# Low-rank adapters of gate and up in 64-row halves of the array, and up moved behind the gate

### What is the reference?

```python
def lora_add(base, inp, A, B):
    Ab = A[layer_idx][lora_indices]
    Bb = B[layer_idx][lora_indices]
    t = jnp.einsum('bri,bni->bnr', Ab, inp)
    return base + jnp.einsum('bor,bnr->bno', Bb, t) * SCALE
gate = lora_add(jnp.einsum('bnh,fh->bnf', x, W_gate), x, A_gate, B_gate)
up = lora_add(jnp.einsum('bnh,fh->bnf', x, W_up), x, A_up, B_up)
act = jax.nn.silu(gate) * up
down = lora_add(jnp.einsum('bnf,hf->bnh', act, W_down), act, A_down, B_down)
```

### What does the change do?

The adapters of gate and up become one function that runs behind both products. A group of 256 tokens is cut in halves of 128 tokens, whose non-zero rank values lie in rows 0 to 63 and 64 to 127. In a first phase gate takes the first half of each group with the upper 64 rows while up takes the second half with the lower 64, matmul by matmul in turn; in a second phase they change places. Between the phases TensorE waits for its own first phase. The up products move from behind the down products of the unit before to right behind the gate's, and the transposes come last.

```diff
+        half_done = sem("half_done")
...
-            def up_or_gate(u, j, part, c, dst, done):
+            def up_or_gate(j, part, c, dst):
 
-                par, slot = j // 4 % 2, j % 2
+                par = j // 4 % 2
                 for k in range(KH):
                     at = slice(FW_AT[part] + k * P, FW_AT[part] + (k + 1) * P)
                     three(pe, dst[:, :], fw_hi[par][:, at], fw_lo[par][:, at],
                           hx_hi_at(c, k), hx_lo_at(c, k), k == 0, False)
-                if part == 0:
-                    pe.wait_ge(lbl_done, u + 1)
-                for g in range(GPC):
-                    at = col(GPC * c + g, GT)
-                    mm = three(pe, dst[:, col(g, GT)], lb_hi[:, slot, g, col(part)],
-                               lb_lo[:, slot, g, col(part)], rk_hi[:, part, at], rk_lo[:, part, at],
-                               False, g == GPC - 1)
-                mm.then_inc(done, 1)
+
+            def adapters(u, j, c):
+
+                slot = j % 2
+                pe.wait_ge(lbl_done, u + 1)
+                for phase in range(2):
+                    if phase:
+                        pe.wait_ge(half_done, 2 * u + 2)
+                    for g in range(GPC):
+                        for w, x, last in ((lb_hi, rk_hi, False), (lb_hi, rk_lo, False), (lb_lo, rk_hi, g == GPC - 1)):
+                            for part, dst, done in ((0, bank_q, fg_done), (1, bank_k, fu_done)):
+                                t = (phase + part) % 2
+                                rows = slice(t * P // 2, (t + 1) * P // 2)
+                                at, tok = col(GPC * g + t), slice((TPC * c + GPC * g + t) * P, (TPC * c + GPC * g + t + 1) * P)
+                                mm = pe.matmul(dst[:, at], w[rows, slot, g, col(part)], x[rows, part, tok],
+                                               start=False, stop=last and phase == 1)
+                                if last:
+                                    mm.then_inc(done if phase else half_done, 1)
...
                     wait(pe, fg_sil, u)
-                    up_or_gate(u, u, 0, c, bank_q, fg_done)
+                    up_or_gate(u, 0, c, bank_q)
+                    if c == 0:
+                        pe.wait_ge(fl_done, FP * f + 2)
+                    wait(pe, fact_done, u)
+                    up_or_gate(u, 1, c, bank_k)
+                    adapters(u, u, c)
                 if u > 0:
                     down_ranks(u - 1, u - 1)
                     downs()
-                if front:
-                    if u < FUNITS - 1:
-                        transpose_la(u + 1, (u + 1) % 2, (u + 1) // 2 + 1)
-                    if c == 0:
-                        pe.wait_ge(fl_done, FP * f + 2)
-                    wait(pe, fact_done, u)
-                    up_or_gate(u, u, 1, c, bank_k, fu_done)
+                if front and u < FUNITS - 1:
+                    transpose_la(u + 1, (u + 1) % 2, (u + 1) // 2 + 1)
```

### What did one profiled run look like?

One profiled execution on the slowest core, in us unless ns is written; L12 is line 12 of the kernel. 1 busy time (PEld: TensorE's weight loads), 2 busy tenths in 40 slices (PEclk: granted clock), 3 DMA queues, 4 the chain that ended last, 5 costly groups with the idle time before them and its releaser, 6 DMA issues.

```text
span 2395.9 us, 41459 instructions
## 1 busy us (share of the span) xinstructions
PE 2363.7 (99%) x16350; PEld 2002.2 (84%) x16350; DVE 1438.3 (60%) x2051; ACT 1127.1 (47%) x1921; POOL 733.9 (31%) x797
## 2 busy tenths in 40 slices
PE   8999999999999999999999999999999999999998
PEld 6888888888888887788888888888887888888887
DVE  5556555656555567756565556565556656555558
ACT  5645555555545455645455555555554322222224
POOL 5323232333323232323232323333234421111111
PEclk9999999999999999999999999999999999999999
DMA  3211111111211121311111111112114121121122
GB/s 134 89 38 61 50 47 48 47 56 39 74 49 47 47 73 56 123 42 56 38 58 54 47 47 47 56 39 70 52 39 166 55 75 57 52 62 52 52 71 79
DMA packets 98216, 146.39 MB, mean 61 GB/s; under 512 B 6768, under 2 KB 76272, under 8 KB 97136
## 3 DMA queue, kind: packets, MB, share of 16 engines
q1 hardware_dynamic: 90096, 119.93, 15.2%
q0 software_dynamic: 7936, 23.86, 3.3%
HBM read 135.38 MB, written 8.39 MB: 60 GB/s over the span
## 4 chain that ended last, share of the span: by engine, by line
PE 92%; DVE 4%; ACT 2%; issue 2%; DMA 0%; POOL 0%; DVEq 0%; ACTq 0%; SPq 0%
PE bank L387 27%; PE bank L389 27%; PE bank L388 27%; PE bank L757 5%; PE bank L743 2%; PE bank L875 1%; DVE s_lo L1380 1%; PE bank L994 1%; PE bank L992 1%; DVE t L1429 0%; DVE tg L1407 0%; ACT go_hi L1082 0%; PE bank L848 0%; PE bank L974 0%; DVE t_lo L1361 0%
## 5 line engine op out<-in xcount | busy, mean ns | idle before, releaser
L387 PE MATMUL bank<-t_hi,s_hi 128*128 128x512 f32 x1330 | 536.2, 403 | 4.2 <-DVE tg L1407 2.3
L388 PE MATMUL bank<-t_lo,s_hi 128*128 128x512 f32 x1330 | 520.3, 391 | 0.0
L389 PE MATMUL bank<-t_hi,s_lo 128*128 128x512 f32 x1330 | 520.0, 391 | 0.0
L1380 DVE TENSOR_TENSOR s_lo<-raw,s_hi 128x512 fp32r<-128x512 f32 x381 | 324.1, 866 | 101.4 <-ACT s_hi L1032 100.5
L536 POOL TENSOR_TENSOR sq_acc<-sq_acc,sq 128x512 f32<-128x512 f32 x124 | 162.1, 1308 | 592.6 <-ACT sq L1070 592.6
L1050 ACT ACTIVATE snap<-bank 128x512 f32<-128x512 f32 x381 | 225.5, 596 | 196.3 <-PE bank L389 194.1
L1449 DVE TENSOR_TENSOR acc<-acc,bank 128x512 f32<-128x512 f32 x240 | 164.9, 687 | 229.4 <-PE bank L389 229.2
L387 PEld LDWEIGHTS bank<-t_hi,s_hi 128*128 128x128 f32 x1330 | 250.3, 188 | 56.0 <-issue 4.0
L389 PEld LDWEIGHTS bank<-t_hi,s_lo 128*128 128x128 f32 x1330 | 249.9, 188 | 53.5
L388 PEld LDWEIGHTS bank<-t_lo,s_hi 128*128 128x128 f32 x1330 | 250.4, 188 | 46.8 <-issue 0.2
L520 POOL TENSOR_TENSOR raw<-raw 128x256 f32<-128x256 f32 x127 | 99.8, 786 | 595.1 <-DMA raw<-set_w_dram 595.1
(11 more groups left out here) (156 smaller groups left out, 4387.9 us busy)
## 6 DMA issues: line engine op xcount, KB each, us to landing
raw<-set_w_dram SPq DMA_DIRECT2D x127, 512.0 KB, 3.8
raw_o<-out_w_dram SPq DMA_DIRECT2D x32, 512.0 KB, 4.4
fraw<-ffn_w_dram SPq DMA_DIRECT2D x33, 256.0 KB, 2.7
mb<-misc_dram SPq DMA_DIRECT2D x32, 129.0 KB, 4.1
acc<-x_tok_dram SPq DMA_DIRECT2D x4, 1024.0 KB, 5.8
xst<-x_t_dram SPq DMA_DIRECT2D x4, 1024.0 KB, 11.4
out_dram<-res SPq DMA_DIRECT2D x16, 256.0 KB, 2.0
h_spill_dram<-hst SPq DMA_DIRECT2D x4, 512.0 KB, 4.0
```

Of the source, the lines that this page charges most:

```text
L387: pe.matmul(dst, w_h, x_h, start=first, stop=False, skip_group_check=open_bank)
L388: pe.matmul(dst, w_h, x_l, start=False, stop=False, skip_group_check=open_bank)
L389: return pe.matmul(dst, w_l, x_h, start=False, stop=last, skip_group_check=open_bank)
L1380: dve.tensor_tensor(s_lo[:, w % 2, GROUPS[g], :], raw[:, w % 2, GROUPS[g], :], s_hi[:, w % 2, GROUPS[g], :].bitcast(F32), ALU.subtract).th ...
```

### How fast was the old version?

| what | value |
|---|---|
| time, median of three | 2397.47 us |
| profiled execution, its own time | 2397.66 us |
| its span | 2395.9 us |
| TensorE busy | 2363.7 us (99%) |
| TensorE weight loads busy | 2002.2 us (84%) |
| VectorE busy | 1438.3 us (60%) |
| ScalarE busy | 1127.1 us (47%) |
| GpSimd busy | 733.9 us (31%) |
| granted TensorE clock | 0.998 |

### What happened to the run time?

New time over old: 1.014, so slower.

The changed kernel takes 2430.32 us (median of four, 2429.31 to 2431.77) against 2397.93 us before in the same comparison: a ratio of 1.014, 95% interval 1.0127 to 1.0152. It is 32.4 us slower, 0.74 us in each of 44 units. The forecast was 2408 us, with a range of 2384 to 2446.

A forecast was written before the change was run, and what follows sets the result against it. The prediction took TensorE, busy 99% of the span, as the bound. Pairs -10 us, the wait between phases +13 and the order's wait for VectorE's product +7 gave +10 us: 2408 us, range 2384 to 2446.

The forecast's parts named there:

- the wait between the phases: On TensorE between the two adapter phases: 0.22 us beyond the pace plus an estimated 0.08 us refill, +13 us over 44 units.
- the wait for VectorE's product in the new order: TensorE needs up's bank before VectorE's later product ends: about 0.2 us in three units of four, +7 us.
- the sum: Gated stage: -10 us for pairs, +13 us between phases and +7 us for the order make +10 us, 2408 us.
- The term of the pairs: In the adapters, gate and up loads pair at 0.101 us, 1.21 us a unit instead of 1.43: -10 us in all.
- The strongest way to faster: Adapter loads hide behind the other half's matmuls: about 0.06 us a pair, -31 us instead of -10, ending at 2387 us.

### Why was the prediction wrong?

**The direction was right and the size was not.** The prediction forecast +10 us as the sum of -10 us (gate's and up's half matmuls run in pairs), +13 us (the wait between the phases) and +7 us (the wait for VectorE's product in the new order). The kernel lost 32 us. That still lies inside the stated range, which was wide enough to hold a term that the sum did not have.

**The main cause of the loss is the half rows, by two costs of about equal size: the wait between the phases and the change between full and half rows.** With the order kept and the adapters put back to 128 rows and 256 tokens the kernel took 2404.7 us, so of the loss the halves have 25.6 us (2430.3 - 2404.7) and the order 7.7 us. With the halves kept and only the wait taken away (the second phase repeating the halves of the first) it took 2417.4 us: the wait is 12.9 us. With the full-row rank products moved between those two phases, so that TensorE changed to half rows and back twice in a unit, it took 2432.0 us: one way in and out is 14.6 us, 0.33 us a unit. Runs of one kernel differ by up to 2.8 us, so each of these differences is good to one or two microseconds.

**The step that failed is the sum: it put the change between full and half rows at nothing, without a reason.** The prediction let the pairs start at full pace behind the full products, and the full products at full pace behind the pairs. In the trace the first pair starts 0.32 us behind the last product instead of 0.23, the second pair 0.16 us behind it instead of 0.11, the first full product 0.21 us behind the last pair and the next after 0.22 instead of 0.12, about 0.34 us in all. The weight load shows where it comes from: between full products it begins 0.22 us ahead of its matmul, and at a border only with it. With the adapters put back to full rows the load leads there too, and the distances are the usual ones. The Trainium skill's page "TensorEngine Tiling (Array Packing)", under "Key Properties", says that changing the tiling mode, and not just the tile, drains TensorE. The trace agrees in kind. One way in and out costs 0.33 us a unit in this case.

The price could have been read before. The attention of the kernel before goes for its scores from the full array to tiles of 128 rows and 32 columns, and back. Its timeline of TensorE, and a line of the waits of its weight loads (us in total, times, longest):

```profile
1023.25 0.39 PE L389 MATMUL bank<-t_hi,s_lo 128*128 128x512 f32 x1
1023.57 0.46 PE L743 MATMUL bank<-qk 128*32 128x32 f32 x32
1023.96 0.50 PE L387 MATMUL bank<-t_hi,s_hi 128*128 128x512 f32 x1
1024.30 0.39 PE L388 MATMUL bank<-t_lo,s_hi 128*128 128x512 f32 x1
...
PEld bank L743 <- issue: 45.2, 127, 0.6
```

It is 0.32 us going in where 0.23 is usual, and 0.34 us behind the first full product: the same two borders. The loads stand idle there 127 times, 0.36 us each; in the changed kernel they do so 0.35 us at each way into half rows. The prediction took from this place only how fast the small loads run and not what stands at its edges.

**The term of the pairs was too large, and its ground was misread.** Gate and up did run beside each other, 24 matmuls in twelve slots. The prediction expected that because the attention's scores make 32 loads in 0.35 us, which it read as loads on different rows of the array. These tiles have all 128 rows and 32 columns each, so the row showed loads on different columns; that different rows behave alike came out right by luck. A slot, however, took 0.112 us and not the 0.101 us of the attention's matmuls, so by the trace they gave 0.09 us a unit, 4 us in all instead of 10. By the times it was less: without the wait 12.7 us stay above the order alone, of which one way in and out is 14.6 us, which leaves 2 us as the gain, no more than the noise. The columns were halved, but 256 columns at 0.119 us had hardly been slower than a slot that holds two weight loads of 128 columns.

**The wait between the phases was sized rightly:** +13 us forecast, 12.9 us measured, the change of places included. It is 0.25 us from the last pair to the next beyond the pace, and 0.05 us behind that until the pace is back. The page "TensorEngine Tiling (Array Packing)" of the Trainium skill, under "Gotcha 1: PSUM Pressure", says that different row tiles cannot access the same PSUM bank at the same time, and that the program has to see to that; this is what the wait is for. No run here shows what would happen otherwise: phases that change places without it were not tried.

**The order was sized rightly too, in part by luck:** +7 us forecast, 7.7 us measured with the order alone. About 6 us are the 28 waits of 0.2 us for VectorE's product, in units where it also splits one of the large weights; the forecast counted 33 of them. The rest is at the second unit, which the forecast did not have: TensorE now comes 2.5 us (3.1 us with the halves) too early for VectorE's rank values and runs its next products at the lower clock, some 1.3 us more; the kernel before had a wait of 1.6 us in that unit for VectorE's split result instead.

By the trace the terms now close: -4 us for the pairs, +13 for the wait, +15 for the change of rows and +8 for the order make +32 us.

**The strongest way to faster did not come:** a pair in 0.06 us would have needed the loads hidden behind the other half, and the measured slot of 0.112 us is nearly twice that.

### What carries over to other kernels?

When small matmuls are packed into parts of the array, price the way in and out as well as the pace inside: here 0.33 us per visit, more than the packing gave back (0.05 to 0.09 us for twelve pairs). By these numbers a visit would have to hold some 45 to 80 such pairs to break even, an estimate that no run here tests. Read that price at any place where the kernel already changes between the full array and parts of it, from the starts of the matmuls on both sides of the border. If two parts must change places on one PSUM bank, add the wait between them (0.29 us here). Full-row work in the place of the wait is no way out: with the rank products between two phases that needed no wait the kernel took 2432.0 us, as long as with the wait.

The kernel before pays such borders already. Its attention shows 0.09 us going in and 0.11 us behind the first full product, so its 127 visits cost some 25 us by estimate, if they all look like the one shown; joining them is untested here.

### What did the runs show of the hardware?

Halving the rows and the columns of a matmul with 128 columns of weights did not halve its slot: 0.119 us for 128 rows and 256 columns, 0.112 us for a pair of 64 rows and 128 columns each, with 24 loads in twelve slots.

In the gated block one short stretch ran at the lower clock. Busy time and granted clock (the sixth figure after the stretch) of the changed kernel around its second unit:

```profile
1865.00:1870.00 5.00, 1.83 (x22) 1.41 (x20) 1.92 (x2) 3.66 (x4) 0.52 (x1) 1.00 0.58 153
1870.00:1874.00 4.00, 4.00 (x12) 3.09 (x12) 2.55 (x4) 1.62 (x4) 3.72 (x3) 0.57 0.13 48
1874.00:1880.00 6.00, 5.91 (x46) 4.85 (x45) 6.00 (x5) 1.09 (x3) 2.19 (x2) 1.00 0.01 1
```

TensorE had stood still for 3.1 us there. Shortly after it went on the clock fell to its lower level of 1.2 GHz (0.57 is the mean of four microseconds) and products came 0.43 us apart instead of 0.23; about 1.5 us were lost that way. With the new order and the adapters of before, TensorE stood still for 2.5 us at the same place, and the granted clock was 0.66 over five microseconds there; in the kernel before it stayed at 1.00 in that unit.
